# Probabilities transposed and normalised in one TensorE product with a diagonal of the reciprocal sums

## The diff under test

GpSimd no longer multiplies the probabilities. It writes, for each block of queries and each head of the pair, a 128x128 diagonal with the reciprocal sums on it, by one multiplication of the identity with the broadcast reciprocals ("dg"). The transposes become products of the unscaled probabilities (stationary) with that diagonal (moving), which gives the scaled probabilities transposed. In the causal attention block 0 of the stored probabilities belongs to the first queries, and blocks 1 and 2 to the second, so they take diagonals 0, 1 and 1. Two diagonal buffers are added for each attention; the state-space block's negated A now lies in the place of its input, which frees room. The planner's durations of the steps and its weights, by which the order of all engines is made, are new.

```diff
--- before.py
+++ after.py
@@ -334,10 +334,10 @@
         add(t + 1.5, ("mx", p), DVE, 1.15, [("s", p)])
         add(t + 2.8, ("ex", p), SCALAR, 2.5, [("mx", p)] + ([("turn", p - 2)] if p > 1 else []), [("ex", p, i) for i in range(3)])
         add(t + 5.4, ("rc", p), DVE, 0.17, [("ex", p)])
-        add(t + 5.7, ("nm", p), POOL, 2.35, [("rc", p)])
+        add(t + 5.7, ("dg", p), POOL, 1.35, [("rc", p)])
         if p + 1 < NE:
             project(t + 5.6, p + 1)
-        add(t + 12, ("turn", p), PE, 0.7, [("nm", p)], psum=(2, ("tcx", p)))
+        add(t + 12, ("turn", p), PE, 0.7, [("dg", p)], psum=(2, ("tcx", p)))
         add(t + 12.4, ("tcx", p), SCALAR, 0.8, [("turn", p)] + ([("av", p - 2)] if p > 1 else []))
         add(t + 13.1, ("av", p), PE, 0.75, [("tcx", p), ("qkvx", p)], psum=(1, ("o", p)))
         add(t + 13.5, ("o", p), SCALAR, 0.4, [("av", p)] + ([] if p else [Far("keys", ("cvs", 7), 0)]))
@@ -377,8 +377,8 @@
         add(t + 1.0, ("mx", v), DVE, 0.84, [("s", v)])
         add(t + 2.0, ("ex", v), SCALAR, 1.5, [("mx", v)] + ([("turn", v - 2)] if v > 1 else []), [("ex", v, 0)])
         add(t + 3.3, ("rc", v), DVE, 0.17, [("ex", v)])
-        add(t + 3.6, ("nm", v), POOL, 1.4, [("rc", v)])
-        add(t + 5.6, ("turn", v), PE, 0.65, [("nm", v)], psum=(2, ("tcx", v)))
+        add(t + 3.6, ("dg", v), POOL, 0.8, [("rc", v)])
+        add(t + 5.6, ("turn", v), PE, 0.65, [("dg", v)], psum=(2, ("tcx", v)))
         add(t + 6.0, ("tcx", v), SCALAR, 0.8, [("turn", v)] + ([("av", p - 2)] if p > 1 else []))
         if v % NT:
             add(t + 6.6, ("av", p), PE, 1.35, [("tcx", v), ("qkvx", p)], psum=(1, ("o", p)))
@@ -523,15 +523,15 @@
     return steps
 
 Lean = namedtuple("Lean", "begin handicap")
-EVEN, PERIOD = 0.0031, 199
+EVEN, PERIOD = 0.004, 196
 LEANS = {
-    "perceiver": Lean(383, {PE: 0.01, DVE: -0.35, SCALAR: 0.58, POOL: -0.84}),
-    "causal": Lean(229, {PE: -0.08, DVE: -0.27, SCALAR: 0.34, POOL: 4.03}),
-    "cross": Lean(167, {PE: -0.39, DVE: -0.36, SCALAR: 0.59, POOL: 4.3}),
-    "scan": Lean(37, {PE: -0.17, DVE: 0.44, SCALAR: 0.88, POOL: 3.18}),
-    "front": Lean(-13, {PE: -0.55, DVE: -0.12, SCALAR: 9.45, POOL: 26.14}),
-    "keys": Lean(81, {PE: 1.11, DVE: 0.71, SCALAR: 7.76, POOL: 14.41}),
-    "ahead": Lean(3561, {PE: 9.04, DVE: 62.84, SCALAR: 20.12, POOL: 42.01}),
+    "perceiver": Lean(383, {PE: 0.01, DVE: -0.45, SCALAR: 0.8, POOL: 3.04}),
+    "causal": Lean(229, {PE: -0.08, DVE: -0.29, SCALAR: 0.38, POOL: 3.79}),
+    "cross": Lean(173, {PE: -0.43, DVE: -0.23, SCALAR: 0.79, POOL: 4.28}),
+    "scan": Lean(38, {PE: -0.17, DVE: 0.44, SCALAR: 0.87, POOL: 3.45}),
+    "front": Lean(-4, {PE: -1, DVE: -0.09, SCALAR: 10.21, POOL: 23.65}),
+    "keys": Lean(75, {PE: 2.17, DVE: -0.71, SCALAR: 7.59, POOL: 9.56}),
+    "ahead": Lean(3379, {PE: 7.4, DVE: 67.31, SCALAR: 16.01, POOL: 39.45}),
 }
 
 
@@ -637,7 +637,7 @@
                 ("m_a_log", [P, NI, NS]), ("m_conv_b", [P, NI]), ("m_b_dt", [P, NI]), ("m_dp", [P, NI]),
                 ("m_ln_g", [P, ND]), ("m_ln_b", [P, ND]), ("m_w_in", [P, ND, 2 * DI])):
             W[name] = sb(ph1, name + "_sb", shape)[:]
-        a_neg = sb(ph1, "a_neg", [P, NI, NS])
+        a_neg = W["m_a_log"]
         x_in, zT, uT, dtT, y_sum = ([sb(ph1, f"{n}{i}", shape) for i in range(2)] for n, shape in (
             ("x_in", [P, NT, D]), ("zT", [P, NI, T]), ("uT", [P, NI, T]), ("dtT", [P, NI, T]), ("y_sum", [P, NI, T])))
         m_tmp = sb(ph1, "m_tmp", [P, NI, T])[:]
@@ -707,6 +707,8 @@
         x_latT = x_room[:, 6 * T + 3 * SLOT:].rearrange("p (c t) -> p c t", c=ND)
         x_rows, o5 = (x_pairs[i][:, 0:NT * D].rearrange("p (t d) -> p t d", t=NT) for i in range(2))
         x_aT, x_attn, x_probs, x_probsT, x_stat, x_norm = attention_tiles("x", NK * T)
+        a_diagonal = [sb(ph1, f"a_diagonal{i}", [P, NT, 2, P]) for i in range(2)]
+        x_diagonal = [sb(ph1, f"x_diagonal{i}", [P, 2, P]) for i in range(2)]
         contextT = x_room[:, 0:ND * B * S2].rearrange("p (c n) -> p c n", c=ND)
         free_attn = x_attn[:, F0 * ND:]
         context_rows = free_attn[:, 0:10 * D].rearrange("p (i d) -> p i d", d=D)
@@ -1132,11 +1134,12 @@
                 m.then_inc(*A.inc(b, s))
             elif k == "turn":
                 p, both = s[1], two_banks_of(A, b, s)
-                g.wait_ge(*A.done(b, ("nm", p)))
+                g.wait_ge(*A.done(b, ("dg", p)))
                 g.wait_all(psum.free(A, b, s))
                 for j in range(2):
                     for i in range(NK):
-                        m = e.transpose(both[:, j, i * P:(i + 1) * P], a_probs[p % 2][:, j, i * P:(i + 1) * P], ident[:])
+                        m = e.matmul(both[:, j, i * P:(i + 1) * P], a_probs[p % 2][:, j, i * P:(i + 1) * P], a_diagonal[p % 2][:, min(i, 1), j, :],
+                                     start=True, stop=True)
                 m.then_inc(*A.inc(b, s))
             elif k == "av":
                 p, bank = s[1], bank_of(A, b, s)[:, 0:T]
@@ -1234,7 +1237,7 @@
                 p, both, stat = s[1], two_banks_of(A, b, s_of(s)), a_stat[s[1] % 3]
                 g.wait_ge(*A.done(b, ("s", p)))
                 if p >= 3:
-                    g.wait_ge(*A.done(b, ("nm", p - 3)))
+                    g.wait_ge(*A.done(b, ("dg", p - 3)))
                 for t, (a, n) in enumerate(((0, P), (P, T))):
                     m = e.tensor_reduce(stat[:, 0, 2 * t:2 * t + 2], both[:, :, a:a + n], AX.X, ALU.max, negate=True)
                 m.then_inc(*A.inc(b, s))
@@ -1366,13 +1369,11 @@
                 g.wait_ge(*weight_load[3].at(2))
                 g.wait_ge(*A.done(b, "y0"))
                 e.tensor_tensor(x[:], x[:], bcast(W["a_beta"]), ALU.add).then_inc(*A.inc(b, s))
-            elif k == "nm":
+            elif k == "dg":
                 p, stat = s[1], a_stat[s[1] % 3]
                 g.wait_ge(*A.done(b, ("rc", p)))
-                for i, (j, t) in enumerate(((0, 0), (1, 0), (0, 1), (1, 1))):
-                    pr = a_probs[p % 2][:, j, P * t:P + T * t]
-                    m = e.tensor_scalar(pr, pr, stat[:, 2, i:i + 1], 1.0, ALU.mult, ALU.mult)
-                m.then_inc(*A.inc(b, s))
+                e.tensor_tensor(a_diagonal[p % 2].rearrange("p t h k -> p (t h) k"), ident[:].unsqueeze(1).to_broadcast([P, 4, P]),
+                                stat[:, 2, :].unsqueeze(2).to_broadcast([P, 4, P]), ALU.mult).then_inc(*A.inc(b, s))
 
         def sync_cross(e, g, b, s):
             if s == "xload" and b + 2 < B:
@@ -1467,11 +1468,12 @@
                 m.then_inc(*X.inc(b, s))
             elif k == "turn":
                 v, both = s[1], two_banks_of(X, b, s)
-                g.wait_ge(*X.done(b, ("nm", v)))
+                g.wait_ge(*X.done(b, ("dg", v)))
                 g.wait_all(psum.free(X, b, s))
                 for j in range(2):
                     for i in range(NK):
-                        m = e.transpose(both[:, j, i * P:(i + 1) * P], x_probs[v % 2][:, j, i * P:(i + 1) * P], ident[:])
+                        m = e.matmul(both[:, j, i * P:(i + 1) * P], x_probs[v % 2][:, j, i * P:(i + 1) * P], x_diagonal[v % 2][:, j, :],
+                                     start=True, stop=True)
                 m.then_inc(*X.inc(b, s))
             elif k == "av":
                 p, bank = s[1], bank_of(X, b, s)[:, 0:T]
@@ -1510,7 +1512,7 @@
                 v, stat = s[1], x_stat[s[1] % 3]
                 g.wait_ge(*X.done(b, ("s", v)))
                 if v >= 3:
-                    g.wait_ge(*X.done(b, ("nm", v - 3)))
+                    g.wait_ge(*X.done(b, ("dg", v - 3)))
                 e.tensor_reduce(stat[:, 0, 0:2], two_banks_of(X, b, s_of(s))[:, :, 0:KEYS], AX.X, ALU.max, negate=True).then_inc(*X.inc(b, s))
             elif k == "rc":
                 v, stat = s[1], x_stat[s[1] % 3]
@@ -1573,13 +1575,11 @@
         def gpsimd_perceiver(e, g, b, s):
             if s in ("lxb", "ln5b"):
                 norm_root(e, g, X, b, of(s[:-1]), x_norm, NT)
-            elif s[0] == "nm":
+            elif s[0] == "dg":
                 v, stat = s[1], x_stat[s[1] % 3]
                 g.wait_ge(*X.done(b, ("rc", v)))
-                for j in range(2):
-                    pr = x_probs[v % 2][:, j, 0:KEYS]
-                    m = e.tensor_scalar(pr, pr, stat[:, 2, j:j + 1], 1.0, ALU.mult, ALU.mult)
-                m.then_inc(*X.inc(b, s))
+                e.tensor_tensor(x_diagonal[v % 2][:], ident[:].unsqueeze(1).to_broadcast([P, 2, P]),
+                                stat[:, 2, 0:2].unsqueeze(2).to_broadcast([P, 2, P]), ALU.mult).then_inc(*X.inc(b, s))
 
         def sync_perceiver(e, g, b, s):
             if s == "mload" and b + 1 < B:
```

## What the kernel has to compute

```python
# causal self attention (H = 16 heads of E = 64)
scores = jnp.einsum('bhse,bhte->bhst', q, k)
scores = jnp.where(causal, scores / jnp.sqrt(jnp.float32(E)), jnp.float32(-jnp.inf))
attn = jax.nn.softmax(scores, axis=-1)
out = jnp.einsum('bhst,bhte->bhse', attn, v)
...
# perceiver attention (H = 16 heads of DH = 64; keys and values from context and latents)
kv_in = jnp.concatenate([x, lat], axis=1)
...
sim = jnp.where(full_mask[:, None, None, :] == 0, -jnp.inf, sim)
sim = sim - jax.lax.stop_gradient(jnp.max(sim, axis=-1, keepdims=True))
alphas = jax.nn.softmax(sim, axis=-1)
out = jnp.einsum('bhqf,bhfv->bhqv', alphas, v)
```

## Where the time went without the edit

| | before |
|---|---|
| time, median of 3 runs | 3716.82 us (3709.24 to 3720.07) |
| profiled execution, its time and span | 3717.84 us, 3716.0 us |
| mean granted TensorE clock | 0.954 |
| TensorE products busy | 3255.6 us (88%) |
| TensorE weight loads busy | 2462.2 us (66%) |
| VectorE busy | 2638.2 us (71%) |
| ScalarE busy | 2234.9 us (60%) |
| GpSimd busy | 1907.9 us (51%) |
| chain that ended last | TensorE 57%, VectorE 15%, GpSimd 11%, ScalarE 7%, issue 4%, DMA 3% |

### One profiled run, no edit

The page is one execution under the profiler, slowest core; times in us unless marked ns, Lnnn a source line. Parts: engine busy times, 40 slices in busy tenths (PEclk is TensorE's granted clock), DMA queues, the critical chain, the costliest instruction groups (busy, mean ns, idle before and its releaser), DMA issues.

```text
span 3716.0 us, 54074 instructions
## 1 busy us (share of the span) xinstructions
PE 3255.6 (88%) x20076; PEld 2462.2 (66%) x20076; DVE 2638.2 (71%) x3656; ACT 2234.9 (60%) x4997; POOL 1907.9 (51%) x1928
## 2 busy tenths in 40 slices
PE   3878889999999999999999999999998989869879
PEld 2656667777777777777777777777776767644338
DVE  3877878787878777878787878787877642214985
ACT  3546676666666666666666666666665645425552
POOL 1564565757575757575757575757575523110321
PEclk9889999999999999999999999999999999979989
DMA  4343222222222222222222122212122222210002
GB/s 141 95 111 91 65 69 69 69 67 72 67 72 67 72 66 73 66 72 64 75 65 74 63 76 64 74 61 78 62 74 67 78 75 73 85 32 1 0 0 83
DMA packets 343469, 253.42 MB, mean 68 GB/s; under 512 B 32552, under 2 KB 334840, under 8 KB 338600
## 3 DMA queue, kind: packets, MB, share of 16 engines
q1 hardware_dynamic: 343208, 249.97, 22.8%
HBM read 220.09 MB, written 29.80 MB: 67 GB/s over the span
## 4 chain that ended last, share of the span: by engine, by line
PE 57%; DVE 15%; POOL 11%; ACT 7%; issue 4%; DMA 3%; SPq 2%; POOLq 0%; DVEq 0%; ACTq 0%
PE banks L1015 8%; PE banks L1443 6%; PE banks L1111 4%; PE banks L1474 4%; PE banks L1484 4%; POOL x_attn L1581 4%; PE banks L831 3%; POOL a_attn L1374 3%; PE banks L1841 3%; PE banks L1446 3%; DMA cross_w<-w_ternary 3%; PE banks L1460 3%; DVE states L971 2%; PE banks L1127 2%; PE banks L1850 2%
## 5 line engine op out<-in xcount | busy, mean ns | idle before, releaser
L971 DVE TENSOR_TENSOR_SCAN states<-decay,states 128x1024 f32<-128x1024 f32 x256 | 636.2, 2504 | 2.4 <-ACT decay L985 2.1
L1581 POOL TENSOR_SCALAR x_attn<-x_attn,x_stat 128x333 f32<-128x333 f32 x512 | 353.2, 703 | 399.0 <-DVE x_stat L1518 398.8
L985 ACT ACTIVATE decay<-dtT,a_neg 128x255 f32<-128x255 f32 x1024 | 441.5, 498 | 109.7 <-DVE states L971 109.3
L1000 POOL TENSOR_TENSOR y_sum<-y_sum,states 128x512 f32<-128x512 f32 x256 | 329.4, 1287 | 285.6 <-DVE states L975 285.1
L1374 POOL TENSOR_SCALAR a_attn<-a_attn,a_stat 128x128 f32<-128x128 f32 (+1 forms) x512 | 351.5, 703 | 181.3 <-DVE a_stat L1244 181.3
L965 DVE TENSOR_TENSOR states<-uT,banks 128x1024 f32<-128x1024 f32 x256 | 309.0, 1213 | 85.0 <-POOL y_sum L1002 69.3
L1514 DVE TENSOR_REDUCE x_stat<-banks 128x2 f32<-128x666 f32 x256 | 216.5, 846 | 203.2 <-PE banks L1466 202.9
L1002 POOL TENSOR_TENSOR y_sum<-y_sum,states 128x512 f32<-128x512 f32 x256 | 326.0, 1273 | 20.1
L1564 ACT ACTIVATE x_attn<-banks 128x768 f32<-128x768 f32 x256 | 207.2, 809 | 209.6 <-PE banks L1474 208.8
L1474 PE MATMUL banks<-ident,x_attn 128*128 128x128 f32 x1536 | 222.7, 282 | 113.7 <-POOL x_attn L1581 54.2
L975 DVE TENSOR_TENSOR states<-states,banks 128x1024 f32<-128x1024 f32 x256 | 304.9, 1209 | 12.8 <-PE banks L952 12.6
(11 more groups left out here) (254 smaller groups left out, 7486.0 us busy)
## 6 DMA issues: line engine op xcount, KB each, us to landing
cross_w<-w_ternary SPq DMA_DIRECT2D x32, 1024.0 KB, 5.0
x_weight<-p_wk SPq DMA_DIRECT2D x136, 128.0 KB, 2.5
x_weight<-p_wv SPq DMA_DIRECT2D x136, 128.0 KB, 2.4
a_weight<-a_wq_scaled SPq DMA_DIRECT2D x128, 128.0 KB, 2.5
a_weight<-a_wk SPq DMA_DIRECT2D x128, 128.0 KB, 2.5
a_weight<-a_wv SPq DMA_DIRECT2D x128, 128.0 KB, 2.3
x_weight<-p_wq_scaled SPq DMA_DIRECT2D x128, 128.0 KB, 2.5
wo<-a_wo SPq DMA_DIRECT2D x16, 1024.0 KB, 5.8
```

Source lines behind the costliest of these rows:

```text
L971: e.tensor_tensor_scan(f, d, f, 0.0, ALU.mult, ALU.add).then_inc(*S.inc(b, s))
L985: m = e.activation(decay[c // 2][:, c % 2, q, 1:T], dtT[b % 2][:, c, 1:T], ACT.Exp, scale=a_neg[:, c, 2 * n + q:2 * n + q + 1])
L1000: e.tensor_tensor(part_of, part_of, state[i][:, :, 0, :], ALU.add).then_inc(*S.inc(b, ("acc", n, i, 0)))
L1581: m = e.tensor_scalar(pr, pr, stat[:, 2, j:j + 1], 1.0, ALU.mult, ALU.mult)
```

## On the chip

New time over old: 1.0104, so slower.

The changed kernel takes 3754.3 us, the median of 4 runs (3753.45 to 3755.16), against 3716.65 us for the kernel before: a ratio of 1.0104, 95% interval 1.0087 to 1.0122. It is slower by about 1%; the prediction was 3683 us, in a range of 3640 to 3722.

The account below looks back on a forecast made before the run. TensorE was taken to set the pace, so only its idle time could be won: 25 to 30 us from shorter GpSimd latency plus perhaps 5 to 10 us from the order, about 35 us together, giving 3683 us, range 3640 to 3722.

Parts of the forecast that it names:

- TensorE's work stays as it is: TensorE's turning of the probabilities: an ordinary 128x128 by 128 product takes 276 ns, a transpose 282 ns, so no added work.
- Together about 35 us: TensorE's wait before the transposes: the total gain from shorter GpSimd latency and an order planned with shorter steps.
- the 25 to 30 us forecast for them: TensorE's wait for GpSimd's scaling before the transposes: roughly half of 54.2 us goes with the shorter latency.
- the 5 to 10 us forecast for it: Rest of TensorE's wait before the transposes: an order planned with shorter steps may recover perhaps 5 to 10 us.
- The 56.7 us of waiting for the weights of the cross attention are not touched: TensorE's waiting for the cross attention's weights: the change leaves these 56.7 us as they are.
- The forecast of the other side: New order opens longer waits for loads and exponentials than the shorter scaling saves: about 3735 us; chance of slower 0.11.
- the estimates were 0.6 and 1.1 us: GpSimd's diagonals over 128x256 or 128x512 numbers: about 0.6 and 1.1 us, at 2.1 ns a column.
- the 420 us by which GpSimd's work was to fall: GpSimd's work: loses some 0.8 us x 256 and 1.7 us x 128, about 420 us, but isn't the limit.

## Review

### Why the prediction was wrong

**The main cause of the slowdown.** Turning the probabilities by an ordinary float32 product takes two TensorE instructions over 128 columns for each block, and a transpose takes one. With transposes put back and everything else of the change kept, the kernel took 3589.6 us instead of 3754.3: the products cost 164.7 us, more than the 133 us that the other parts of the change won (3722.5 to 3589.6). Put alone into the kernel before, they cost 205 us (3927.4 us beside 3722.5). TensorE was busy for 92% of the steady stretch (551.97 of 600 us), and most of the added work lengthens the kernel: 165 of 247.5 us in the new order, and in the order of before 205 of 241 us (3255.6 to 3497.0 us busy).

**"TensorE's work stays as it is": the step that failed.** The prediction compared a row of ordinary products (128x128, x1024, 135.6 us, mean 276 ns) with the row of transposes (x1536, 222.7 us, mean 282 ns) and took the mean of one instruction for the price of one block. The x1024 are instructions for 512 products: the code makes 4 such products in each of 128 projections. By block it is 135.6/512 = 0.265 us for a product and 222.7/1536 = 0.145 us for a transpose. For 2304 blocks the difference is 276 us; the groups grew by 264.5 us (from 222.7 + 107.1 to 394.6 + 199.7). Everything for the right answer stood in the profile and the code of before, and the step was a count that was not made. Issuing each transpose twice, with nothing else changed from the 3589.6 us kernel, gave 3740.2 us, so a second instruction for each block accounts for all but about 14 of the 164.7 us.

What stays open is how much of this cost an order made for it would hide. The planner counts 0.70 and 0.65 us for a turn in both kernels (causal and perceiver), and a turn of products takes 1.44 us; no order planned with that duration was tried.

The Trainium skill, FP8 and Floating Point Precision, TensorE Precision Notes, says that true FP32 makes 4 passes through the array. The trace agrees: 8 instructions (4 products of 128 columns) take 0.89 us from start to the next start at the full clock, 0.22 us for a product, and by the page's 4 passes, taking one column in each clock of 2.4 GHz, an estimate is 4 x 128 / 2.4 = 213 ns. The trace has two instructions for a product, not four; how the passes are divided between them is not shown. The Trainium skill, TensorE: Matmul & The Clock Gate, Terms, calls the transpose mode 4 times faster for FP32; here it is 1.8 times, 0.80 us for six blocks against 1.44, and the measurement decides.

**"Together about 35 us" gained from the shorter step and the new order: right in direction, too small by almost four times.** With transposes, the diagonals and the new order (the planner's new durations and weights) together gained 133 us (3722.5 to 3589.6). The prediction took half of the 54.2 us that TensorE waited for the scaling, and little for the order. Alone the diagonals brought 35 us (3685.7 beside 3720.3) and the order 31 us (3691.1 beside 3722.5); the diagonals alone are not far from the 25 to 30 us forecast for them, the order alone is at least three times the 5 to 10 us forecast for it, and together they bring twice their sum. The new order counts on the short step. With the long scaling, TensorE waits before the perceiver's turns 95.7 us for GpSimd in place of 54.2; with the diagonals that falls to 16.7 us, and the gain of the order is kept. The old order with the diagonals leaves 52.7 us of waits for the causal exponentials there, which the shorter GpSimd step did not touch (52.5 before). With both parts, and transposes, three waits of TensorE fall by 118 us: for the cross attention's weights from 56.7 us to none at that line, for GpSimd from 54.2 to 16.7, for the causal exponentials before the perceiver's turns from 52.5 to 28.7. Others grow: before the causal turns from 0.2 to 26.1 us, and by 14.1 us for ScalarE where the cross attention's weights are used. Over the kernel the idle time falls by 65 us (460.4 to 395.0).

**"The 56.7 us of waiting for the weights of the cross attention are not touched": wrong.** With the new order these weights are there in time: in the changed kernel TensorE's wait for DMA at that line fell from 56.7 us to none, and only 3.0 us are left at another product with such weights. In the order of before it stays, with the diagonals alone (59.4 us) as with the products alone (58.5 us).

**The clock, which the sum did not have.** In the kernel before the steady stretch from 600 to 3000 us had a granted clock of 0.97, in the changed kernel 1.00. The windows of the kernel before around one of the waits for the weights (length, busy PE, PEld, DVE, ACT, POOL, clock, DMA share, GB/s):

```profile
1550.00:1558.00 8.00, 7.32 (x34) 6.06 (x32) 7.67 (x19) 3.84 (x10) 4.04 (x4) 1.00 0.37 109
1558.00:1566.00 8.00, 4.31 (x16) 3.29 (x17) 6.36 (x8) 7.91 (x10) 2.54 (x2) 0.69 0.55 182
1566.00:1572.00 6.00, 6.00 (x25) 5.06 (x25) 2.24 (x2) 4.40 (x9) 5.20 (x5) 0.85 0.00 0
1572.00:1578.00 6.00, 5.49 (x38) 4.74 (x37) 3.36 (x8) 1.60 (x3) 1.64 (x3) 1.00 0.54 153
```

TensorE idles for 3.7 us of the second window while the weights land; the mean clock there is 0.69, a mixture of the levels 1.2 and 2.4 GHz, and 0.85 in the next 6 us, though TensorE is busy in all of them; then it is full again. So such a wait costs its length and some slow work behind it: the 512 instructions on these weights are busy for 146.4 us in the kernel before and for 114.3 us in the changed kernel, 32 us less. The same 20076 instructions were busy for 3255.6 us at a mean clock of 0.954 in the kernel before, and for 3191.3 us at 0.972 in the new order with diagonals and transposes: 3255.6 x 0.954 / 0.972 = 3195. Of the 130 us between these two profiled spans (3716.0 and 3586.3 us) 64 are thus busy time, and the clock accounts for nearly all of it; the other 65 are idle time (460.4 against 395.0). With the new order alone the busy time fell by 34 us and the idle time rose by 8.

**The forecast of the other side** (slower, at about 3735 us, through longer waits in the new order) was near in size by luck and wrong in kind. The new order, put alone into the kernel before, made it 31 us faster; it closed the waits for the weights, and of the waits for exponentials it moved some 20 us from the perceiver's turns (52.5 to 29.5 us) to the causal ones (0.2 to 22.1 us). In the changed kernel its gain hid 126 us of the products' cost. With the products' measured cost the prediction's own sum would have been 3717 - 35 + 165 to 205, or about 3850 to 3890 us; the change in the old order took 3880.4 us.

**GpSimd's diagonals** were priced rightly where nothing disturbs them: the estimates were 0.6 and 1.1 us, the medians are 0.612 and 1.041 us. But the means are 0.680 and 1.526 us, see below. Of the 420 us by which GpSimd's work was to fall, 338 came off these two steps (707.6 to 369.3 us busy), and 272 off the engine: other steps of GpSimd take longer in the new order. GpSimd was not the limit, so this moved nothing in the forecast.

### What to carry to other kernels

Before an operation of one kind is exchanged for another on TensorE, divide the count in the profile's row by the number of products that the code makes there: in this kernel a float32 product is two instructions and a float32 transpose one, and the mean of one instruction (275 to 282 ns for both) says nothing of it. Where TensorE sets the pace, here busy for 92% of the steady stretch, taking work off an engine with time to spare at the price of work on TensorE is a bad exchange: 260 us less of GpSimd's work (1907.9 to 1648.0 us busy) bought 35 us in the order of before, 276 us less (1910.0 to 1634.4) bought 101 us in the new one, and the products cost 205 and 165 us. When a change comes with a new order, time the order, the operations and both together: here two parts that brought 31 and 35 us alone brought 133 us together, and a kernel with both but without the products is 4.4% faster than the change (3589.6 us), though that kernel leaves out the scaling, which it would still have to do somewhere.

### What the runs showed of the hardware

**GpSimd beside VectorE's scans.** Of the 128 causal diagonals (one GpSimd instruction over 128x512) 97 take 1.03 to 1.17 us and 30 take 2.9 to 3.04 us, three times as much. GpSimd's line in the kernel after: duration ns min/median/max.

```profile
L1375 POOL TENSOR_TENSOR a_diagonal<-ident,a_stat x128: 1030/1041/3036, 320.3 to 3205.2; 128x512 f32<-128x512 f32 x128
```

The timeline of the kernel after at a long one and at the VectorE scans beside it:

```profile
1497.65 5.96 DVE L973 TENSOR_TENSOR_SCAN states<-decay,states 128x1024 f32<-128x1024 f32 x2
1498.43 3.03 POOL L1375 TENSOR_TENSOR a_diagonal<-ident,a_stat 128x512 f32<-128x512 f32 x1
```

The 3.03 us diagonal lies inside two scans of VectorE that take 5.96 us from the start of the first to the end of the second, where two scans a little earlier take 2.28 and 2.29 us each. It is not the only one: all 30 long diagonals overlap such a scan by 2 us or more, and none of the 97 short ones does. The short ones often run beside other work of VectorE, which makes them at most 0.13 us longer. In the order of before 63 of the 128 are long, again each of them beside a scan, with a median of 2.06 us (1.04 to 3.03); three short ones touch a scan there. The Trainium skill, SBUF — State Buffer, Terms, speaks of a port pair that VectorE and GpSimd share, held by one for a whole instruction while the other is blocked. These overlaps fit that, but no run changed the scans alone, so it is not shown to be the cause.
